# One score projection by the product of the query and key weights, layer scalings on ScalarE, and a new order of steps in the pipeline

**Profile.** The page is one execution under the profiler, slowest core; times in us unless marked ns, Lnnn a source line. Parts: engine busy times, 40 slices in busy tenths (PEclk is TensorE's granted clock), DMA queues, the critical chain, the costliest instruction groups (busy, mean ns, idle before and its releaser), DMA issues.

```text
span 487.5 us, 7918 instructions
## 1 busy us (share of the span) xinstructions
PE 366.1 (75%) x2308; PEld 328.6 (67%) x2308; DVE 331.5 (68%) x862; ACT 205.1 (42%) x466; POOL 240.2 (49%) x399
## 2 busy tenths in 40 slices
PE   4394999999999998540024899999999999992000
PEld 1294999999999997430013799999999999991000
DVE  7553687778787876788983576767766676640692
ACT  4231445454464452260000346565565656542241
POOL 3363677777777765300005402654738365054495
PEclk9889799999999999765555899999999999998555
DMA  6623113233233211190004233745556475032833
GB/s 178 140 75 100 57 58 113 80 88 109 66 103 91 58 56 58 38 192 1 0 0 138 68 124 118 177 115 135 132 150 143 151 169 116 10 40 29 226 87 103
DMA packets 44676, 47.42 MB, mean 97 GB/s; under 512 B 11851, under 2 KB 36550, under 8 KB 44646
## 3 DMA queue, kind: packets, MB, share of 16 engines
q1 hardware_dynamic: 37940, 38.91, 28.5%
q0 software_dynamic: 5632, 7.36, 9.2%
q10 hardware_dynamic: 1074, 0.79, 0.6%
HBM read 32.38 MB, written 14.67 MB: 97 GB/s over the span
## 4 chain that ended last, share of the span: by engine, by line
PE 66%; DVE 12%; POOL 6%; SPq 6%; DMA 4%; issue 3%; ACT 2%; POOLq 0%; DVEq 0%
PE pz L796 16%; PE pall L809 16%; PE pall L705 8%; PE pall L674 7%; DVE wproj L1071 5%; PE pall L681 3%; SPq L425 3%; PE pall L715 3%; DMA stage<-in_x 2%; PE pz L661 2%; POOL stage L1351 2%; SPq L383 2%; PE pall L722 1%; PE pall L821 1%; PE pall L782 1%
## 5 line engine op out<-in xcount | busy, mean ns | idle before, releaser
L1322 POOL DMA_INDIRECT y_rows<-rows,didx x32 | 51.1, 1596 | 95.0 <-ACT rows L608 87.7
L796 PE MATMUL pz<-halves 128*128 128x448 f32 x384 | 90.3, 371 | 2.1 <-DVE halves L1150 2.1
L809 PE MATMUL pall<-halves 128*128 128x448 f32 x384 | 90.1, 370 | 0.9 <-DVE halves L1145 0.9
L796 PEld LDWEIGHTS pz<-halves 128*128 128x128 f32 x384 | 73.4, 191 | 9.0 <-DVE halves L1150 2.5
L809 PEld LDWEIGHTS pall<-halves 128*128 128x128 f32 x384 | 70.9, 188 | 7.3 <-DVE halves L1145 1.0
L592 ACT ACTIVATE wproj<-pz,b1t 128x448 f32<-128x448 f32 x64 | 40.7, 635 | 74.1 <-PE pz L796 74.1
L1312 POOL DMA_INDIRECT rows<-x_rows,gidx x32 | 34.9, 1090 | 61.6 <-DVE gidx L1130 52.0
L1143 DVE CAST halves<-wproj 128x448 fp32r<-128x448 f32 x64 | 27.0, 422 | 50.1 <-ACT wproj L592 50.1
L705 PE MATMUL pall<-halves 128*112 128x256 f32 x396 | 53.3, 289 | 8.6 <-DVE halves L981 8.6
L705 PEld LDWEIGHTS pall<-halves 128*112 128x112 f32 x396 | 48.9, 179 | 9.5 <-DVE halves L981 7.3
L1220 POOL TENSOR_TENSOR rs<-rs,neghalf 112x1 f32<-112x1 f32 x88 | 50.1, 570 | 7.3
(11 more groups left out here) (208 smaller groups left out, 722.2 us busy)
## 6 DMA issues: line engine op xcount, KB each, us to landing
stage<-in_w SPq DMA_DIRECT2D x32, 512.0 KB, 4.3
stage<-in_x SPq DMA_DIRECT2D x64, 108.0 KB
x_rows<-x SPq DMA_DIRECT2D x22, 224.0 KB, 3.0
y_rows<-zero SPq DMA_DIRECT2D x22, 112.0 KB
stage<-y_rows SPq DMA_DIRECT2D x3, 448.0 KB, 5.5
out<-stage SPq DMA_DIRECT2D x7, 192.0 KB
scratch<-y_rows SPq DMA_DIRECT2D x2, 448.0 KB, 8.2
wproj<-in_w_proj ACTq DMA_DIRECT2D x1, 768.0 KB
```

What stands on the lines that cost most here:

```text
L796: m = nc.tensor.matmul(bank(k % 2)[:, 0:SLOTS], w[:, c, k * 128:(k + 1) * 128], xs[:, e % 2, c, :], start=(n == 0), stop=(n == 3 * EC - 1))
L809: m = nc.tensor.matmul(pall[:, 2 * (e % 2) + o, 0:SLOTS], w[:, k, o * 128:(o + 1) * 128], hs[:, k % 2, :], start=(k == 0 and n == 0), stop ...
L1322: pool.indirect_dma_start(y_rows, bass.IndirectOffsetOnAxis(ap=didx[:, k:k + 1], axis=0), y[:, e % 2, j, :], None, compute_op=ALU.add).the ...
```

**Starting point.**

| what | us |
|---|---|
| median of three runs | 490.07 (488.89 to 490.28) |
| profiled execution, its own time | 489.28 |
| its span in the profile | 487.5 |
| granted TensorE clock, mean over the span | 0.874 of full |
| TensorE / VectorE / ScalarE / GpSimd busy | 366.1 / 331.5 / 205.1 / 240.2 |
| query and key copies of ScalarE, one (L527, 88 of them) | 0.356 |
| scaling of x1 on VectorE (L1023), of x2 (L1033), one | 0.398, 0.407 |
| addition of the router's bias on VectorE (L1007), one | 0.165 |
| x statistics on VectorE, one of two a tile (L889) | 0.541 |

**Reference program.**

```python
z = _layernorm(patches, ln1_g, ln1_b)
z = jnp.einsum('bnp,pe->bne', z, W_proj) + b_proj
z = _layernorm(z, ln2_g, ln2_b)
h = concatenate([cls, z], axis=1) + pos_emb
...
q = jnp.einsum('blh,oh->blo', x, Wq) + bq          # x = _layernorm(h)
k = jnp.einsum('blh,oh->blo', x, Wk) + bk
v = jnp.einsum('blh,oh->blo', x, Wv) + bv
attn = softmax(where(eye, mask_value, einsum('blh,bmh->blm', q / 256, k)))
h = h + einsum('blm,bmh->blh', attn, v)
...
logits = jnp.einsum('bsd,de->bse', x, router_w) + router_b   # x = _layernorm(h)
# top 2 of 8 experts, capacity, gelu experts, scatter, a last layer norm
```

**Modification.** The scores come from one projection of the normalised rows by the product of the query and key weights, made once on the chip in the first two steps; the query bias goes in with that projection, and one more column of the value product carries the rest. Three layer scalings go from VectorE to ScalarE, with a third small operation on GpSimd for each of two; the gain and the mean of the second norm are applied in one operation of VectorE. The router's bias is added for all tiles at once, and the last norm's offset (lnb) is added by GpSimd during the experts. x has four slots instead of two. Each engine's order of stages is new, and a tile takes one step more. Of the steps of TensorE and VectorE the lines that go are left out here.

```diff
-        xin = stage[0:P, 0:2 * PD].rearrange("p (s f) -> p s f", s=2)
-        xn = stage[0:P, 2 * PD:4 * PD].rearrange("p (s f) -> p s f", s=2)
+        xin = stage[0:P, 0:4 * PD].rearrange("p (s f) -> p s f", s=4)
+        xn = stage[0:P, 4 * PD:5 * PD]
...
-            def step(i, par):
-                t = i + 2
+            for t in range(2, 4):
+                sp.wait_ge(s_xz, t + 1)
+                load_x(t, t)
+
+            def step(i, slot):
+                par = slot % 2
+                t = i + 4
                 if live(t):
                     need(sp, x_n, i + 1)
-                    load_x(t, par)
+                    load_x(t, slot)
...
-            def step(i, par):
+            high_x(0)
+            norm_x(1, 1)
+
+            def step(i, slot):
+                par = slot % 2
+                odd = 1 - par
+                t = i - 5
+                if live(t):
+                    need(act, x2T_ps, t + 1)
+                    need(act, l_ps, t)
+                    nc.scalar.copy(x2T[:, :], bank(3)[:, 256:256 + EC * P]).then_inc(x2T_sb, 1)
+                t = i + 1
+                if live(t):
+                    high_x(t)
+                if isinstance(i, int) and i == 0:
+                    act.wait_ge(c_wT, 2)
+                    nc.scalar.copy(wqs[:, :, :], bank(3)[:, 0:EC * ED].rearrange("p (c e) -> p c e", c=EC)).then_inc(c_ws, 1)
+                    nc.scalar.copy(wks[:, :, :], bank(4)[:, 0:EC * ED].rearrange("p (c e) -> p c e", c=EC)).then_inc(c_ws, 1)
                 t = i - 3
+                if live(t):
...
+                t = i - 2
+                if live(t):
+                    need(act, t_ps, t + 1)
+                    need(act, s_ps, t)
+                    for c in range(EC):
+                        a = nc.scalar.activation(tT[:, c, :], bank(3)[:, c * P:(c + 1) * P], ACT.Identity,
+                                                 bias=tb[:, c:c + 1])
+                    a.then_inc(t_sb, 1)
+                t = i - 1
+                if live(t):
+                    plain(act, (x1T_ps, t - 1), (h_nb, t + 1))
+                    nc.scalar.activation(x1[:, odd, :], tile_of(H, t), ACT.Identity, bias=rs[:, 2, 2:3],
+                                         scale=rs[:, 2, 1:2]).then_inc(x1_ok, 1)
+                t = i - 5
+                if live(t):
+                    plain(act, (l_ps, t + 1))
+                    nc.scalar.copy(LG[:, :, at(t)] if not isinstance(t, int) else LG[:, :, t:t + 1],
+                                   bank(2)[0:P, 256:256 + E].rearrange("p (e a) -> p e a", a=1)).then_inc(l_sb, 1)
+                t = i
+                if live(t):
+                    plain(act, (z_2, t + 1), (z_rs, t + 1))
+                    nc.scalar.activation(tile_of(H, t), z2[:, :], ACT.Copy, scale=rs[:, 1, 1:2]).then_inc(z_sc, 1)
...
+                t = i + 2
+                if live(t):
+                    norm_x(t, (slot + 2) % 4)
+                t = i - 4
+                if live(t):
+                    plain(act, (x2T_ps, t - 1), (x2_out[par], 16 * (t // 2) if isinstance(t, int) else (t - par) * 8),
+                          (g_nb, t + 1))
+                    nc.scalar.activation(x2[:, par, :], tile_of(H, t), ACT.Identity, bias=rs[:, 3, 2:3],
+                                         scale=rs[:, 3, 1:2]).then_inc(x2_ok, 1)
+                t = i - 1
+                if live(t):
+                    need(act, x1T_ps, t + 1)
...
+                t = i - 2
                 if live(t):
                     need(act, s_nmx, t + 1)
                     need(act, pT_ps, t)
-                    need(act, r_inv, t - 1)
+                    need(act, g_h, t - 1)
                     nc.scalar.activation(prob[:, :], masked[:, :], ACT.Exp, bias=nmax[:, 0:1], scale=1.0 / ED,
...
+            def turn_x(t):
+                need(pe, x_n, t + 1)
+                need(pe, xT_lo, t)
+                for c in range(PC):
+                    m = nc.tensor.transpose(bank(c // 3)[:, (c % 3) * P:(c % 3 + 1) * P],
+                                            xn[:, c * 128:(c + 1) * 128], ident[0:P, 0:P])
+                m.then_inc(xT_ps, 1)
+
+            turn_x(0)
+            pe.wait_ge(c_dve, 2)
+
+            def step(i, slot):
+                par = slot % 2
+                odd = 1 - par
+                t = i - 3
+                if live(t):
+                    if isinstance(t, int) and t == 0:
+                        pe.wait_ge(c_tv, 4)
                     need(pe, x1T_sb, t + 1)
+                    need(pe, t_sb, t)
+                    need(pe, x2T_sb, t - 2)
+                    xt_ = x1T[:, odd, :].rearrange("p (c r) -> p c r", c=EC)
+                    for o in range(EC):
                         for c in range(EC):
+                            m = nc.tensor.matmul(bank(3)[:, o * P:(o + 1) * P], wqk[:, c, o * 128:(o + 1) * 128],
+                                                 xt_[:, c, :], start=(c == 0), stop=(c == EC - 1))
+                    m.then_inc(t_ps, 1)
+                t = i - 3
+                if live(t):
                     need(pe, v_sb, t)
                     for c in range(EC):
+                        m = nc.tensor.matmul(bank(4)[0:P, 0:ED + 1], xt_[:, c, :], wv[:, c, :],
                                              start=(c == 0), stop=(c == EC - 1))
                     m.then_inc(v_ps, 1)
+                t = i - 6
                 if live(t):
                     need(pe, x2T_sb, t + 1)
                     need(pe, l_sb, t)
+                    need(pe, z_2, i if not isinstance(i, int) else min(i, TILES))
                     for c in range(EC):
+                        m = nc.tensor.matmul(bank(2)[0:P, 256:256 + E], x2T[:, c * P:(c + 1) * P], rw[:, c, :],
                                              start=(c == 0), stop=(c == EC - 1))
                     m.then_inc(l_ps, 1)
+                t = i - 3
+                if live(t):
+                    need(pe, t_sb, t + 1)
+                    need(pe, s_msk, t)
+                    need(pe, pT_sb, t)
+                    for c in range(EC):
+                        m = nc.tensor.matmul(bank(5)[0:P, 0:P], tT[:, c, :], xt_[:, c, :],
+                                             start=(c == 0), stop=(c == EC - 1))
+                    m.then_inc(s_ps, 1)
+                t = i - 4
+                if live(t):
+                    need(pe, pT_sb, t + 1)
+                    need(pe, v_sb, t + 1)
+                    need(pe, g_h, t)
+                    nc.tensor.matmul(bank(7)[0:P, 0:ED], probT[:, :], v[:, par, 0:ED], start=True, stop=True)\
+                        .then_inc(o_ps, 1)
+                t = i - 2
+                if live(t):
+                    need(pe, x1_ok, t + 1)
+                    need(pe, x1T_sb, t)
+                    for c in range(EC):
+                        m = nc.tensor.transpose(bank(6)[:, c * P:(c + 1) * P],
+                                                x1[:, par, c * 128:(c + 1) * 128], ident[0:P, 0:P])
+                    m.then_inc(x1T_ps, 1)
                 t = i
                 if live(t):
                     need(pe, xT_lo, t + 1)
+                    need(pe, z_2, t)
+                    need(pe, l_sb, t - 5)
...
+                t = i - 5
+                if live(t):
+                    need(pe, x2_ok, t + 1)
+                    need(pe, x2T_sb, t)
+                    need(pe, t_sb, t + 3 if not isinstance(t, int) else min(t + 3, TILES))
+                    for c in range(EC):
+                        m = nc.tensor.transpose(bank(3)[:, 256 + c * P:256 + (c + 1) * P],
+                                                x2[:, odd, c * 128:(c + 1) * 128], ident[0:P, 0:P])
+                    m.then_inc(x2T_ps, 1)
+                t = i + 1
+                if live(t):
+                    turn_x(t)
+                if isinstance(i, int) and i == 0:
+                    pe.wait_ge(c_a, N_A)
+                    for k, w in enumerate((wq, wk)):
+                        for o in range(EC):
+                            for c in range(EC):
+                                m = nc.tensor.transpose(bank(3 + k)[:, o * ED + c * 128:o * ED + (c + 1) * 128],
+                                                        w[:, c, o * 128:(o + 1) * 128], ident[:, :])
+                        m.then_inc(c_wT, 1)
+                if isinstance(i, int) and i == 1:
+                    pe.wait_ge(c_ws, 2)
+                    pe.wait_ge(c_bq, 1)
+                    for o in range(EC):
+                        for c in range(EC):
+                            nc.tensor.matmul(bank(3)[:, o * ED:(o + 1) * ED], wqs[:, c, o * 128:(o + 1) * 128],
+                                             wks[:, c, :], start=(c == 0), stop=(c == EC - 1))
+                    for o in range(EC):
+                        for k, w in enumerate((wks, wqs)):
+                            for c in range(EC):
```

(136 more changed lines are left out.)

287 lines of the change are left out of this document (77 added, 210 removed).

**Predicted.** The prediction took TensorE alone to bound the tower; 490.1 us less 15.5 for 22 tiles, less 5 at the start, plus 4 of setup, gave about 474 us, range 467 to 483.

**Outcome.** Change in run time: -4.3%.

The changed kernel takes 468.25 us as the median of four runs (467.41 to 470.26) against 490.09 us before: a ratio of 0.9565, with a 95% interval of 0.9549 to 0.9581. The time is near the lower end of the range that was given. The profiled execution spans 465.7 us.

What follows compares the result with a forecast made beforehand.

Steps and rivals of the forecast that it cites:

- TensorE's floor: Tower: halving the query and key products' 16 passes takes 0.90 us off each tile's 7.52 us, leaving 6.63 us.
- the allowance for waits: Tower: small waits in the scores' path before the transpose make a tile about 6.8 us, above TensorE's 6.63.
- That the other engines stay below the floor: Tower, per tile: VectorE about 5.2 us and ScalarE about 4.4 after the moved operations, all under 6.6.
- The start: From 25 to 80 us: about 5 us of TensorE's 6.2 us idle come back, against some 4 us of setup.
- The cause named: At the start: x loads stand behind a fill that holds the queue for 14.28 us, then land in 6.78 us.
- The means named: At the start: four x slots let the next loads go out ahead of the fill, about 5 us back.
- The setup: At the start: 8 weight transposes, 4 products of 256 columns and small bias products cost some 4 us, with their copies.
- The experts: After the tower: the experts stay as they are, with GpSimd's moved additions filling idle time, so no cost is charged.

**Why the prediction was right in its time and wrong in two of its terms.**

The kernel went from 490.09 to 468.25 us, where 474 us had been forecast, from 467 to 483. The direction and the range held. The main cause of the gain is that TensorE, which paces the tower, has 8 passes fewer per tile, and that the new order of steps, with the work that it moves between engines, lets this through: with the 8 passes put back and all else as changed, the kernel took 487.25 us, 19.0 us more. By the trace a tile takes 6.66 us instead of 7.53, 14.8 us over the 17 tiles from tile 4 to the last; up to the end of tile 4's projection the kernel is 12.3 us shorter, and against both stand 5.0 us that the experts lost.

- **TensorE's floor.** The forecast took 0.9 us off a floor of 7.52 us and allowed small waits: 6.8 us a tile. Measured: 6.66, with TensorE busy for 79.57 of 80 us. With the score products issued twice, which puts the 8 passes back into the changed kernel, a tile took 7.54 us. So TensorE does set the pace there, and the allowance for waits was too large.
- **That the other engines stay below the floor.** This was forecast from busy sums: VectorE about 5.2 us, ScalarE 4.4 per tile. VectorE has 61.67 / 80 x 6.66 = 5.1, ScalarE 58.53 / 80 x 6.66 = 4.9. ScalarE was sized too low, as its three scalings of 256 columns take 0.51 to 0.60 us each, where one on VectorE takes 0.40; it still lies under the floor. What the forecast did not see is that busy sums under the floor are not enough. With 8 passes in the old order, the key projection left out, a tile took 7.34 us, and 7.31 to 7.35 with one suspect at a time lessened (the lnb additions, the scalings, the number of x slots). VectorE's 64.27 of 80 us look like room there, but the chain of waits is a loop of VectorE and GpSimd without TensorE, one round of it in 7.29 us. Which of the moved steps and operations opens the loop stays open.
- **The start.** This step failed in size: 5 us back against 4 us for making the weights' product, so about 1 us net. With five tiles at 0.7 us, which belong to the same stretch, the forecast had 4.5 us up to the end of tile 4's projection, and measured were 12.3. The cause named was right, the x loads behind the fill: with the fill alone moved out of the old kernel, tile 4's projection ended 6.0 us earlier and the kernel took 485.62 us, and in the changed kernel the fill holds the queue for 13.74 us behind the loads of seven tiles. The means named was measured only with 8 passes in the old order, where four x slots took the kernel from 486.08 to 482.36 us. The setup was about as sized, 3.8 us of products and 1.0 us of transposes. The missing pieces are TensorE's idle time, which fell from 21.2 to 11.5 us, where moving the fill alone brings it to 16.1; the clock behind the late load, where 16 passes took 3.41 us instead of 1.79; and the longer pipeline, which has two tiles' score and value products ahead of tile 4's projection and not three. How the gain divides between the slots and the order was not separated.
- **The experts.** "GpSimd's moved additions fill idle time there" was wrong. The time was idle on GpSimd, and not free: the additions took 1.02 us each instead of 0.73, VectorE's casts 0.518 instead of 0.423 on average, and the experts 173.0 us instead of 168.0. With the additions back in the tower and all else as changed, the experts took 167.9 us and the kernel 462.99.

The errors partly cancelled: 7.8 us too little up to tile 4, 14.8 instead of 12.0 us for the 17 tiles behind it, and 5.0 us not charged to the experts. The total is better than its terms, and that it came within 6 us is in part luck.

**What to carry to other kernels.**

Taking work off the engine that paces a pipeline pays only as far as the in-order queues of the others let it: here 0.87 us of 0.9 a tile with the new order and the work moved between engines, 0.19 without. So count, for each engine, how often in a step it waits for another, beside its busy sum. Before moving work into an engine's idle time, look at what the engine beside it runs there: 22 small additions cost 5 us among VectorE's copies and nothing measurable per tile in the tower. And a late load is dearer than its wait when TensorE's clock falls meanwhile: 16 passes took 3.41 us behind one, 1.79 elsewhere.

**What the runs showed of the hardware that I had not expected.**

In three places among the experts VectorE stood still while GpSimd added. A copy of 4 columns, 0.16 us elsewhere, began at 390.67 us, behind the start of three GpSimd additions that ran from 390.55 to 393.19, and ended at 393.23; a cast of 0.395 us took 1.82 beside three others, and one more 1.92. The Trainium skill, in "SBUF — State Buffer", section "Who interferes with whom", says that a copy or cast of VectorE in a two-port mode and a GpSimd instruction need the same pair of ports and that the later one is fully blocked until the first finishes. The trace agrees on the blocking, and no run here shows which mode the copy and the casts were in. In all three places VectorE waited out not one addition but all that were left of the three. Beside VectorE's subtractions with two inputs from SBUF both engines took longer instead: from 247.89 us three additions took 3.20 us, where they took 2.13 beside the casts, and the subtraction 1.04 instead of 0.63.

In the kernel before, TensorE's clock was low behind a stretch of waiting: TensorE was busy for 3.46 of the 8 us from 42 to 50 us, and from 50.00 to 53.45, busy throughout, the granted clock was 0.50. Passes that took 1.79 us at full clock took 3.41 there, about half the speed, so 1.2 instead of 2.4 GHz. A low clock was not only found behind a wait: in the changed kernel with the 8 passes put back it was 0.72 from 30 to 36 us, though TensorE had been busy throughout from 25 us on.
